# In four of sixteen pairs GpSimd adds u and v for all eight units, and ScalarE makes their relu in one instruction

**Trace summary.** The page is one execution under the profiler, slowest core; times in us unless marked ns, Lnnn a source line. Parts: engine busy times, 40 slices in busy tenths (PEclk is TensorE's granted clock), DMA queues, the critical chain, the costliest instruction groups (busy, mean ns, idle before and its releaser), DMA issues.

```text
span 2462.4 us, 93388 instructions
## 1 busy us (share of the span) xinstructions
PE 2441.2 (99%) x33530; PEld 2396.3 (97%) x33530; DVE 2382.0 (97%) x8920; ACT 2324.6 (94%) x5761; POOL 786.0 (32%) x2046
## 2 busy tenths in 40 slices
PE   7999999999999999999999999999999999999998
PEld 7999999999999999999999999999999999999998
DVE  7999999999999999999999999999999999999997
ACT  7999999999999999999999999999999999999996
POOL 2233333332333333333333233333332333333322
PEclk9999999999999999999999999999999999999999
DMA  1000000000000000000000000000000000000000
GB/s 24 5 9 4 9 9 4 9 6 6 9 4 9 9 4 9 5 7 9 4 9 9 4 9 5 7 9 4 9 9 4 9 4 9 9 4 9 8 1 5
DMA packets 38468, 17.66 MB, mean 7 GB/s; under 512 B 4528, under 2 KB 38448, under 8 KB 38448
## 3 DMA queue, kind: packets, MB, share of 16 engines
q1 hardware_dynamic: 37584, 17.06, 2.5%
q10 hardware_dynamic: 864, 0.33, 0.1%
HBM read 13.18 MB, written 4.19 MB: 7 GB/s over the span
## 4 chain that ended last, share of the span: by engine, by line
PE 98%; ACT 1%; DVE 1%; DMA 0%; issue 0%; ACTq 0%; POOL 0%; POOLq 0%; DVEq 0%
PE ring L703 74%; PE contr L719 20%; PE contr L728 1%; PE misc L748 1%; PE misc L740 1%; PE misc L736 1%; PE misc L749 1%; ACT h L587 0%; ACT a L596 0%; PE misc L744 0%; DVE b2len L524 0%; DMA b1c<-in_b 0%; ACTq L667 0%; DVE st L404 0%; DVE h L396 0%
## 5 line engine op out<-in xcount | busy, mean ns | idle before, releaser
L703 PE MATMUL ring<-w2m,h 128*128 128x128 f32 x16384 | 1896.5, 276 | 3.2 <-DVE h L396 3.2
L703 PEld LDWEIGHTS ring<-w2m,h 128*128 128x128 f32 x16384 | 1861.2, 192 | 16.7 <-issue 13.1
L404 DVE BATCH_NORM_STATS2 st<-a 128x6 f32<-128x256 f32 x4096 | 1436.3, 410 | 61.3 <-ACT a L596 51.7
L587 ACT ACTIVATE h<-uv 128x128 f32<-128x128 f32 x4096 | 1309.0, 406 | 0.1
L596 ACT ACTIVATE a<-ring 128x1024 f32<-128x1024 f32 x1024 | 1136.6, 1110 | 111.8 <-PE ring L703 111.8
L396 DVE TENSOR_SCALAR h<-uv 128x128 f32<-128x128 f32 x4096 | 967.6, 292 | 0.0
L719 PE MATMUL contr<-a,z 128*32 128x128 f32 x16384 | 500.3, 277 | 1.3 <-DVE z L566 1.3
L719 PEld LDWEIGHTS contr<-a,z 128*32 128x32 f32 x16384 | 464.0, 108 | 17.2 <-DVE z L566 1.5
L289 POOL TENSOR_TENSOR nw<-y,var 128x64 f32<-128x64 f32 x127 | 45.7, 360 | 781.8 <-ACT y L622 781.8
L278 POOL TENSOR_SCALAR sq<-st,b2len,sums 128x64 f32<-128x64 f32 x127 | 91.9, 724 | 242.3 <-DVE st L404 242.3
L330 POOL TENSOR_SCALAR eprs<-epmv 128x1 f32<-128x1 f32 x64 | 18.9, 295 | 291.7 <-DVE epmv L450 291.7
(11 more groups left out here) (75 smaller groups left out, 865.2 us busy)
## 6 DMA issues: line engine op xcount, KB each, us to landing
adjn<-in_adj SPq DMA_DIRECT2D x64, 64.0 KB, 1.8
nodes<-in_x SPq DMA_DIRECT2D x64, 64.0 KB, 1.9
adjt<-in_adj_t SPq DMA_DIRECT2D x64, 64.0 KB, 1.9
out<-adjn SPq DMA_DIRECT2D x64, 64.0 KB, 1.6
ident<-in_ident ACTq DMA_DIRECT2D x1, 64.0 KB, 2.3
w0t<-in_w_t ACTq DMA_DIRECT2D x1, 64.0 KB, 2.5
b0r<-in_b ACTq DMA_DIRECT2D x1, 64.0 KB, 3.2
w2raw<-in_w SPq DMA_DIRECT2D x1, 64.0 KB, 3.0
```

The source lines that it names most:

```text
L404: last = ve.bn_stats(st[:, n0:n0 + 2, :].rearrange("p e c -> p (e c)"), a[:, g, 2 * b * HID:2 * b * HID + 2 * HID])
L587: last = ac.activation(h[:, p % HRING, half * UNITS + e, :], uv[:, late, 1, :], ACT.Relu, bias=uv[:, late, 0, i:i + 1])
L703: last = pe.matmul(ring[:, 2 * TURN[p] + half, HID * e:HID * (e + 1)], h[:, p % HRING, half * UNITS + e, :], w2m[:, :], start=True, stop=True)
```

**Timings so far.**

- time, median of three runs: 2463.39 us (2462.91 to 2463.7)
- the profiled execution's own time: 2464.31 us
- its span in the profile: 2462.4 us
- busy PE / PEld: 2441.2 us (99%) / 2396.3 us (97%)
- busy DVE: 2382.0 us (97%)
- busy ACT: 2324.6 us (94%)
- busy POOL: 786.0 us (32%)
- granted TensorE clock, mean: 0.999

**Task.**

```python
x = _layernorm(x + _L0_gnn_ref(x, adj, W, b))
hi = jnp.einsum('bsh,hk->bsk', x, W1[:H])
hj = jnp.einsum('bsh,hk->bsk', x, W1[H:])
h = jax.nn.relu(hi[:, :, None, :] + hj[:, None, :, :] + b1)
y = jnp.einsum('bijk,kl->bijl', h, W2) + b2
y = _layernorm(y, gamma, beta)
out = jnp.einsum('bij,bijh->bih', adj, y)
x = _layernorm(x + out)
```

**Modification.**

`SUMMED` names the pairs 8, 9, 14 and 15. For these DVE makes nothing. POOL adds u and v for all eight units in one instruction of 1024 columns into a new buffer `uplusv` of two slots, and ACT takes the relu of these 1024 columns in one instruction, in place of four `Relu` instructions with a bias. On POOL the additions for pairs 8 and 9 stand behind `variance` of the sample before, ahead of `side`; those for pairs 14 and 15 stand behind `variance` of this sample, ahead of `keep_x1` and `newton`. The counts that others wait for on `h_dve` skip the four pairs.

```diff
+    SUMMED = (8, 9, 14, 15)
+    OWN = PAIRS - len(SUMMED)
...
+        uplusv = sb("uplusv", [HID, 2, 2, UNITS, N])
...
+            def add_uv(s, p, first):
+                n = SUMMED.index(p)
+
+                if n >= 2:
+                    gp.wait_ge(h_act, (s - 1) * PAIRS + (SUMMED[n - 2] + 1))
+                elif not first:
+                    gp.wait_ge(h_act, (s - 2) * PAIRS + (SUMMED[n + 2] + 1))
+                gp.wait_ge(u_late, s)
+                gp.wait_ge(uv_late, s)
+                q, c = (2 * p) % COLG, 2 * p // COLG
+                u = uv[:, 1, 0, :].rearrange("p (q c e) -> p q c e", q=COLG, e=UNITS)[:, q:q + 2, c, :]
+                v = uv[:, 1, 1, :]
+                gp.tensor_tensor(uplusv[:, n % 2, :, :, :], u.unsqueeze(3).broadcast_to([HID, 2, UNITS, N]),
+                                 v.unsqueeze(1).unsqueeze(1).broadcast_to([HID, 2, UNITS, N]), ALU.add).then_inc(uplusv_ready, 1)
...
                     variance(s - 1, 1)
+                add_uv(s, 8, first)
+                add_uv(s, 9, first)
+                if not first:
                     side(s - 1, back)
...
                 variance(s, 0)
+                add_uv(s, 14, first)
+                add_uv(s, 15, first)
                 if not last:
                     keep_x1(s + 1, ahead)
...
-                        half_units(ahead, 0)
+                        if ahead not in SUMMED:
+                            half_units(ahead, 0)
...
-                    if not (wraps and last):
+                    if not (wraps and last) and ahead not in SUMMED:
                         half_units(ahead, 1)
...
+            def summed_units(s, p):
+                ac.wait_ge(uplusv_ready, summed_no(s, p))
+                ac.activation(h[:, p % HRING, :, :].rearrange("p e n -> p (e n)"), uplusv[:, SUMMED.index(p) % 2, :, :, :].rearrange("p g e n -> p (g e n)"),
+                              ACT.Relu).then_inc(h_act, 1)
...
-                        half_units(ahead)
+                        if ahead in SUMMED:
+                            summed_units(s, ahead)
+                        else:
+                            half_units(ahead)
...
-                pe.wait_ge(h_dve, base + (p + 1))
+                pe.wait_ge(h_dve, own_no(s, p))
```

More of the change, by code:

```diff
@@ L120, in gnn_two_layer_kernel @@
         h_act = sem("h_act")
+        uplusv_ready = sem("uplusv_ready")
         a_made = sem("a_made")
@@ L198, in ring_reuse, with own_no, summed_no @@
             return next(d for d in range(1, PAIRS + 1) if TURN[p - d] == TURN[p])
+        def own_no(s, p):
+            return (s - 1) * OWN + (p + 1 - len([c for c in SUMMED if c <= p]))
+        def summed_no(s, p):
+            return (s - 1) * len(SUMMED) + (SUMMED.index(p) + 1)
         def half_no(s, half):
@@ L647, in iteration @@
                         ac.wait_ge(uv_made, s + 1)
-                        ac.wait_ge(h_dve, base + EARLY)
+                        ac.wait_ge(h_dve, own_no(s, EARLY - 1))
                         ac.wait_ge(h_act, base + EARLY)
@@ L652, in iteration @@
                     if p == 14 and not last:
-                        ac.wait_ge(h_dve, base + PAIRS)
+                        ac.wait_ge(h_dve, own_no(s, PAIRS - 1))
                         ac.wait_ge(h_act, base + PAIRS)
```

**Outcome.** New time over old: 1.037, so slower.

The changed kernel took 2554.83 us (median of four runs, 2554.63 to 2554.96) against 2463.15 us (median of four runs) for the kernel before. The ratio is 1.037 with a 95% interval of 1.0358 to 1.0383: slower by 3.7%, or 91.7 us, which is 1.43 us for each of the 64 samples.

What follows compares the result with a forecast made beforehand. TensorE, with 98% of the chain of waits, was taken to set the time; savings on VectorE and ScalarE and GpSimd's added work lay off the path, adding 0, so 2463 us, no change, range 2459 to 2473 us.

Steps and rivals of the forecast that it cites:

- That TensorE is the limit and the change saves nothing on the path: Whole kernel: TensorE holds 98% of the chain of waits and keeps the same products and waits; on the path: 0.
- The costs on GpSimd and ScalarE: Per summed pair: GpSimd's 1024-column addition 1.9 to 2.4 us; ScalarE's one 1024-column instruction 1.11 us in place of 1.28 us.
- half speed for one pair (0.85 us more): VectorE's relus beside GpSimd's long additions: at half speed one pair takes 0.85 us more, within the 2.9 us slack.
- The slack of 2.9 us: Between VectorE finishing an h at 1014.0 us and TensorE reading it from 1016.9 us: 2.9 us to absorb delay.
- The way to the slower side: Relus standing still through two additions: up to 3.4 us against 2.9 us slack, 32 us in all; 18% slower by over 0.2%.

**Why the prediction was wrong.**

**The cause.** A GpSimd addition of 1024 columns holds VectorE's relus for as long as it runs. Two additions back to back made four relus, 0.85 us when undisturbed, take 4.34 us. TensorE ran out of `h`, the relus' output, during pairs 5 to 7 of a sample; these stalls are 1.4 us in each of the 64 samples and make the 92 us. With the additions taken out and everything else left the kernel took 2462.0 us; with each addition cut into eight instructions of 128 columns it took 2462.5 us, against 2554.8 us of the change and 2463.2 us before.

**That TensorE is the limit and the change saves nothing on the path: right.** With the additions taken out VectorE's busy share fell from 97% to 89%, and the time stayed within 0.15% of the time before.

**The costs on GpSimd and ScalarE: right.** An addition was put at 1.9 to 2.4 us and took 1.90 us. The one relu of 1024 columns was put at 1.11 us and took 1.06 us. GpSimd made the additions in time in which it had waited for ScalarE's `y`, 781.8 us in 127 times on the page before; it still waited for it afterwards (222.9 us in 127 times, 1.8 us each).

**"half speed for one pair (0.85 us more)": the step that failed.** The forecast let VectorE's relus run at half speed beside the additions, for one pair, and had the slack absorb the 0.85 us. It took the disturbance for a matter of rate, and judged it from an average over all relus, 0.95 us for four against 0.85 us. That average only shows that most of GpSimd's instructions were short then, 0.2 to 0.7 us, and that 2521 of the 4096 relus ran beside none. In its place the runs showed a hold of 4.34 - 0.85 = 3.5 us for two additions back to back. A relu doesn't run slowly beside an addition: it ends 0.08 us after the addition ends, 1932 ns long beside 1896 ns. The kernel before showed this already, in a place with much overlap:

```profile
1010.61 0.40 POOL L318 TENSOR_TENSOR ep<-betar,rsum 128x128 f32<-128x128 f32 x1
1010.62 1.31 DVE L396 TENSOR_SCALAR h<-uv 128x128 f32<-128x128 f32 x4
1011.20 0.46 POOL L321 TENSOR_TENSOR ep<-ep,nodes 128x128 f32<-128x128 f32 x1 [0.18 <-POOL ep L318]
```

The first of these four relus took 468 ns and ended at 1011.09, 0.08 us after the first GpSimd instruction; the third took 525 ns and ended at 1011.74, 0.08 us after the second one. The other two, which didn't have to wait, took 273 and 274 ns. All 253 relus of over 400 ns in the trace of the kernel before ended 0.08 to 0.09 us after a GpSimd instruction: they were held, not slowed.

The Trainium skill, "SBUF — State Buffer", section "SBUF: two separate sides", states this rule: VectorE in a 2-port mode and GpSimd take a shared pair of ports as an exclusive lock for a whole instruction, and the loser blocks. The trace agrees, with two relus of 1932 ns each beside two additions of 1896 ns, the additions having begun first; that the relus run in a 2-port mode is not shown by any run here.

**The slack of 2.9 us, the time from VectorE's last relu of a pair to TensorE's reading it: mis-sized.** It was read at pair 6. At pair 7 h was ready 12.2 us after TensorE's block of five pairs began and read 14.7 us after it, so 2.5 us, and a TensorE that waits starts about 0.2 us after the last relu (1036.04 to 1036.26 with only pairs 8 and 9 summed on GpSimd), which leaves 2.3 us. With only pairs 8 and 9 summed, h of pair 7 came 3.1 us later than before: 3.1 - 2.3 = 0.8 us a sample, against 0.76 us measured.

**The way to the slower side: right in its mechanism, too small.** The forecast named relus that stand still for each addition as the strongest way to slower, and priced them at 0.5 us a sample, 2495 us in all; it was 1.4 us. The forecast itself didn't go by it. Beside the slack, it left out what the other two additions of a sample do. Alone they cost nothing: with only pairs 14 and 15 summed the kernel took 2463.4 us, ratio 0.9998 (0.9988 to 1.0008). But they use up VectorE's idle time (span less busy time: 80.4 us in the kernel before, 26.3 us with them alone), so that it comes to the first couple late. The held relus start 6.7 us after TensorE's block began with pairs 8 and 9 alone (1027.43 - 1020.74), as in the kernel before (1010.62 - 1003.92), and 7.4 us after it with all four (1007.17 - 999.78). These 0.7 us go straight into the stall: 64 x 0.7 = 45 us, against 2554.8 - 2512.4 = 42.4 us measured. So 48.8 us come from the first couple and 42.4 us from the second couple on top of it.

**What to carry to other kernels.**

Before work goes to an idle GpSimd, look at the longest VectorE instruction that overlaps a GpSimd one, and at whether both end together, not at a mean. The relus here were held until the GpSimd instruction ended, and it matters how many of these there are back to back and how much slack the consumer has at that place. Work that must go there can be cut into short instructions; here eight of 128 columns cost GpSimd 55% more time and gave back the whole loss of the kernel. First, though, ask whether the relieved engine is the limit: here TensorE was, and without the additions nothing was won.

**What the runs showed of the hardware.**

- One addition held one relu. Of four relus beside two additions back to back, the first started with the first addition and the second with the second; each lasted 1932 ns and ended 0.08 us after its addition. The second relu didn't come in between the additions: it started at 1009.02, the second addition at 1008.98.
- VectorE's statistics were not held. With each addition cut into eight instructions of 128 columns, four of them took 1.39 us in the midst of the additions (1011.71, while GpSimd added from 1010.23 to 1016.10), as they do elsewhere; their mean over that whole kernel was 410 ns, against 412 ns with the additions taken out. Beside the additions of 1024 columns the evidence is thin: only 7 statistics overlapped one by more than 0.2 us, the longest of 427 ns.
- Sixteen additions of 128 columns back to back took 5.87 us, 0.37 us each, with the relus among them; two of 1024 columns took 3.75 us.
- VectorE at 99% busy had no effect on the time with only pairs 14 and 15 summed on GpSimd. Held time counts as busy (a held relu is listed with 1932 ns), so the share alone doesn't tell how much work was done.
